# Message pass: who issues the store of a block's rows, and what the mask's load waits for

## The diff under test

SyncE now issues the store of the rows. In the turn for the pair n, n+1 it issues the two loads of totals, then the stores of blocks n-7 and n-6, each once ScalarE's copy is done, and then the mask's load. The mask's load waits for the spreading of the mask of block n-3 alone (`s_dec`), no longer for that block's scan. ScalarE keeps the copy and loses the wait and the issue. The last seven stores follow SyncE's loop; in the turns that would name a block before the first there is none.

```diff
             def mask_load(p, i, u):
                 if u % 2:
                     return
-                s_res.done(sp, p, i, u, back=U - 1)
+                (s_dec if p == MSG else s_res).done(sp, p, i, u, back=U - 1)
...
+            def rows_store(i, u):
+
+                s_rev.done(sp, MSG, i, u)
+                sp.dma_start(runs1_d.rearrange("(h n) c -> h n c", h=2)[:, bass.ds(blk(i, u) * BLK, BLK), :]
+                             .rearrange("h (p j) c -> p h (j c)", j=J),
+                             obuf_f[:, u * BLK:(u + 1) * BLK].rearrange("p (h q) -> p h q", h=2)).then_inc(s_out.sems[u], 16)
+
+            def message_moves(i):
+
+                for u in range(0, U, 2):
+                    attr_load(MSG, i, u)
+                    attr_load(MSG, i, u + 1)
+                    for n in (7, 6):
+                        if not (isinstance(i, int) and i * U + u < n):
+                            rows_store(i + (u - n) // U, (u - n) % U)
+                    mask_load(MSG, i, u)
...
-                    with sp.Fori(1, IT) as i:
-                        for u in range(U):
-                            if p == MSG:
-                                if u % 2 == 0:
...
+                    if p == MSG:
+                        message_moves(1)
+                        with sp.Fori(2, IT) as i:
+                            message_moves(i)
+                        for n in range(NB - 7, NB):
+                            rows_store(n // U, n % U)
+                    else:
...
                     .then_inc(s_rev.sems[u], 1)
-                s_rev.done(act, MSG, i, u)
-                act.dma_start(runs1_d.rearrange("(h n) c -> h n c", h=2)[:, bass.ds(blk(i, u) * BLK, BLK), :]
-                              .rearrange("h (p j) c -> p h (j c)", j=J),
-                              to.rearrange("p (h q) -> p h q", h=2)).then_inc(s_out.sems[u], 16)
```

More of the change, by code:

```diff
@@ L507, in _ @@
                         sp.dma_start(mid_i[:, :], dst[H:H + 1].rearrange("(a n) -> a n", a=1).broadcast_to([2, 1])).then_inc(s_mi, 16)
-                    with sp.Fori(1, IT) as i:
-                        for u in range(U):
-                            if p == MSG:
-                                if u % 2 == 0:
+                    if p == MSG:
[5 more added lines that the diff above has]
+                    else:
+                        with sp.Fori(1, IT) as i:
+                            for u in range(U):
+                                if p == SOFT:
                                     attr_load(p, i, u)
-                                    attr_load(p, i, u + 1)
                                     mask_load(p, i, u)
[L515 to L523, removed]
+                                    seed_work(p, i, u)
+                                elif u % 2 == 0:
+                                    for v in (u, u + 1):
+                                        seed_work(p, i, v)
+                                        attr_load(p, i, v)
+                                    mask_load(p, i, u)
                 if p == STAT:
```

## The computation

```python
total = _batchnorm(total @ fc_w.T + fc_b, bn1_w, bn1_b)
gate, core = jnp.split(total, 2, axis=1)
messages = jax.nn.sigmoid(gate) * jax.nn.softplus(core)
aggr = jax.ops.segment_sum(messages, dst, num_segments=N)
```

## The kernel as it stood

| what | value |
|---|---|
| median of 3 runs | 10569.1 us |
| profiled execution: its time, its span | 10570.14 us, 10568.4 us |
| stores of rows, first and last issue | 5387.4 and 6137.3 us, 196 of them |
| Exp of the logs (L1116) from 5500 to 6000 us | 129, so 3.88 us a block |
| busy from 5500 to 6000 us: VectorE, ScalarE, GpSimd, TensorE | 436.8, 403.4, 277.3, 211.3 us |
| DMA engines from 5500 to 6000 us | 61% busy, 202 GB/s |

### One profiled run, no edit

How to read it: one execution, slowest core, us unless ns; L and a number is a source line. 1 busy time by engine, 2 the same in 40 slices (tenths; PEclk the granted TensorE clock), 3 DMA queues, 4 the chain that set the end, 5 groups by cost and what they waited for, 6 DMA issues and landing times.

```text
span 10568.4 us, 124127 instructions
## 1 busy us (share of the span) xinstructions
PE 5527.7 (52%) x33901; PEld 4454.6 (42%) x33999; DVE 6613.1 (63%) x9196; ACT 2250.9 (21%) x3204; POOL 7100.7 (67%) x7048
## 2 busy tenths in 40 slices
PE   4666656459886666666644423333333434333333
PEld 3444444348885555445522213333333333333333
DVE  6777777789913555555578855555555555555555
ACT  1111111148700111111158821111111111111111
POOL 6777777626604777777755537777777577777774
PEclk8777787679997888888855555556556655556566
DMA  8777777524486777777756625555555355555552
GB/s 182 195 196 194 196 197 197 149 91 206 194 341 219 233 236 237 240 233 234 238 185 203 203 64 125 124 125 124 126 124 126 74 126 124 126 123 126 125 126 67
DMA packets 2347310, 1784.10 MB, mean 169 GB/s; under 512 B 1805829, under 2 KB 1977610, under 8 KB 2342282
## 3 DMA queue, kind: packets, MB, share of 16 engines
q1 hardware_dynamic: 774743, 879.12, 25.3%
q10 hardware_dynamic: 1356944, 617.91, 21.4%
q0 software_dynamic: 215456, 284.72, 11.7%
HBM read 921.34 MB, written 861.11 MB: 169 GB/s over the span
## 4 chain that ended last, share of the span: by engine, by line
POOL 53%; issue 22%; DVE 12%; PE 5%; ACT 4%; DMA 2%; ACTq 1%; SPq 1%; POOLq 0%; DVEq 0%
POOL arena L601 52%; DVE obuf L1894 3%; ACT arena L1116 2%; POOL feat L693 2%; PE ph L927 2%; PE pn L927 1%; DVE neg L1894 1%; DVE pos L1894 1%; ACT obuf L1086 1%; DMA arena<-in_x_dram,idx_src 1%; ACTq L1089 1%; ACT arena L1122 1%; DVE work L1437 0%; DVE arena L1476 0%; PE pn L763 0%
## 5 line engine op out<-in xcount | busy, mean ns | idle before, releaser
L601 POOL DMA_INDIRECT arena<-table_d,idx_src x3136 | 2959.0, 944 | 1123.4 <-issue 955.4
L765 PE MATMUL pn<-work,wblk 128*128 128x128 f32 x3136 | 1049.9, 438 | 2386.3 <-DMA arena<-table_d,idx_src 2386.3
L765 PEld LDWEIGHTS pn<-work,wblk 128*128 128x128 f32 x3136 | 838.0, 327 | 2525.6 <-issue 1844.9
L601 POOL DMA_INDIRECT arena<-in_x_dram,idx_src x1568 | 1495.7, 954 | 514.5 <-issue 469.4
L601 POOL DMA_INDIRECT arena<-tsrc_d,idx_src x1568 | 1479.5, 944 | 477.9 <-issue 477.9
L1378 DVE TENSOR_SCALAR idx_src<-src_all 128x8 int32 (+1 forms) x784 | 147.9, 190 | 2317.9 <-PE pn L766 1590.1
L766 PE MATMUL pn<-ident,arena 128*128 128x128 f32 x4704 | 1375.3, 392 | 0.0
L766 PEld LDWEIGHTS pn<-ident,arena 128*128 128x128 f32 x4704 | 1177.1, 306 | 0.0
L1476 DVE STREAM_TRANSPOSE arena<-work 128x512 f32<-128x512 f32 x1568 | 991.4, 680 | 98.2 <-DVE work L1437 98.2
L1437 DVE TENSOR_TENSOR_SCAN work<-keep,work,pn 128x512 f32<-128x512 bf16 x588 | 752.8, 1280 | 245.4 <-PE ph L778 200.9
L755 PE MATMUL pn<-work,weT 128*128 128x512 f32 x784 | 552.0, 794 | 663.3 <-DMA arena<-tsrc_d,idx_src 634.0
(11 more groups left out here) (402 smaller groups left out, 11166.3 us busy)
## 6 DMA issues: line engine op xcount, KB each, us to landing
runs_d<-arena ACTq DMA_DIRECT2D x2352, 192.0 KB
adj_d<-feat SPq DMA_DIRECT2D x37, 3136.0 KB, 10.8
seed_d<-nothing SPq DMA_DIRECT2D x392, 256.0 KB
arena<-seed_d SPq DMA_DIRECT2D x392, 256.0 KB, 6.8
attr<-in_edge_attr_dram SPq DMA_DIRECT2D x392, 256.0 KB
feat<-total_d SPq DMA_DIRECT2D x196, 512.0 KB
keep<-keep_d SPq DMA_DIRECT2D x588, 128.0 KB
feat<-adj_d SPq DMA_DIRECT2D x37, 1600.0 KB, 9.0
```

Source lines behind the costliest of these rows:

```text
L601: g.indirect_dma_start(out=to, out_offset=None, in_=table, in_offset=bass.IndirectOffsetOnAxis(ap=idx, axis=0))\
L765: mm(to, wblk[:, PNA.index(p), j, :], feat_to[u], start=True, stop=False, skip_group_check=True)
```

## On the chip

The kernel now needs 0.65% less time.

The changed kernel takes 10503.1 us (median of 4 runs, 10496.8 to 10504.2); the kernel before takes 10568.9 us beside it. The ratio is 0.9935, with a 95% interval from 0.9921 to 0.9949: 66 us less. The forecast was 35 us less, so the direction was right and the size about half.

What follows compares the result with a forecast made beforehand. ScalarE bounds the message pass at 3.88 us a block, then a chain through VectorE's cap and softplus at 3.70; 196 x (3.88 - 3.70), about 35 us saved from 10569, gives 10534 us, range 10502 to 10560.

Steps and rivals of the forecast that it cites:

- ScalarE sets the pace before: Message pass: ScalarE paces the 3.88 us blocks; moving wait and issue off it takes some 0.6 us of each block away.
- A second chain: Message pass: cap, Exp, Ln, softplus, cap of the next block, needing 3.5 to 3.76 us a block, close behind ScalarE.
- The loop's turn: ScalarE's loop in the message pass: its turn adds about 0.3 us every fourth block and should vanish in new slack.
- Softplus at 0.85 to 0.95 us: VectorE in the message pass: most softplus will probably run beside GpSimd at that length; 3.70 us a block was taken.
- its own bounds: The second chain's need in the message pass, 3.5 to 3.76 us a block, by softplus of 0.68 to 0.94 us.
- The mask's wait as a help for GpSimd's loads: Message pass: loads of totals go out earlier, GpSimd, waiting 222 of 500 us for them, follows VectorE's product instead.
- The strongest way to a slower kernel: Message pass: totals queued with stores reach GpSimd late, holding up the cap; 4.1 us a block, 10612 us; slower 0.08.
- Nothing moves ahead of the pass: Stages ahead of the message pass, and behind it: no change in time.

## Looking back

### Why the prediction had the direction right and the size too small

The main cause of the outcome: the store's wait and issue left ScalarE, which had paced the message pass at 3.88 us a block, and the pass then ran at the pace of the chain cap, Exp, Ln, softplus, which takes 3.51 us a block as long as softplus isn't held up by GpSimd. 196 times 0.37 us is 72 us; the pass became 70.9 us shorter, and the whole kernel 66 us faster (ratio 0.9935).

- **ScalarE sets the pace before, and the change takes about 0.6 us a block off it: right.** The idle time between its copy and its gate went from 0.66 us to none. With only the mask's wait changed and the store left on ScalarE, the kernel was no faster (ratio 1.0003), although GpSimd no longer waited for any load.

- **A second chain is close behind and takes over: right.** After the change the Exp waits 0.36 us in each block for VectorE's cap. With the cap placed ahead of softplus, which cuts that chain, the block fell from 3.51 to 3.20 us and the time by another 0.54%. The loop's turn on ScalarE vanished in the new slack, as forecast: the 3.51 us between two Exps and the 3.50 us average over 143 blocks agree.

- **Softplus at 0.85 to 0.95 us, since it would run beside GpSimd: wrong, and the step that failed.** The forecast put the new block at 3.70 us within bounds of 3.5 to 3.76. It read rightly that GpSimd would follow VectorE's product once loads came early, and that most softplus would run beside a scaling: 143 of 196 do. But it took "beside" for "slowed". What counts is how far the scaling has got. A softplus that starts 0.2 to 0.4 us into a scaling takes 0.97 to 1.06 us in the kernel before; those 143 start less than 0.1 us after the scaling and take 0.69, and it is GpSimd's scaling that is drawn out, from a mean of 1.09 us to 1.28, where it has time to spare. The block took 3.51 us, not 3.70: 196 times 0.19 is 37 us, which with the 35 us forecast is the 72 of the pass. The trace of before already held the answer: 12 softplus there start within 0.1 us of a scaling, and they take 0.71 us. The forecast looked at a few long softplus and not at when the scaling beside each had begun.

- **The range did not follow its own bounds.** The chain's lower bound, 3.5 us a block, gives 196 times 0.38, or 74 us less: 10495 us. The range stopped at 10502 us, and the result lies at that end of it, since softplus came out at its shortest.

- **The mask's wait as a help for GpSimd's loads: right in what it moves, but its worth was not seen.** The forecast counted the earlier loads as neutral or slightly harmful. With the store alone moved the kernel gained only 0.21% (ratio 0.9979, 3.77 us a block, softplus at 0.90 us), because GpSimd then starts whenever loads land, and 154 of 196 softplus were held up by a scaling under way. The pass took 743.2 us so and 691.5 us with both halves. Each half alone is worth little, 22.6 us and nothing; together they give 66 (by the ratios 0.21%, nothing and 0.65%, since the chips differ).

- **That it is the place of GpSimd's work and not the loads was shown from both sides.** Holding GpSimd's scaling back in the changed kernel, with all work and loads the same, brought softplus to 0.955 us, the block to 3.77 us and the gain down to 0.18% (ratio 0.9982). And leaving the loads late while GpSimd scaled only 64 of 512 columns brought softplus to 0.70 us and the block to 3.51 us. The two passes, 741.6 and 693.4 us, stand beside the changed kernel's 691.3.

- **The strongest way to a slower kernel, loads and stores in one queue making GpSimd late: it did not come about.** After the change no wait of GpSimd for a load of totals is left in the steady part of the pass, where it had been 222 of 500 us.

- **Nothing moves ahead of the pass: not contradicted.** It began 5.1 us later in the profiled execution after the change. Kernels with the same code ahead of it scatter by 11 us on one chip, so this is not shown to come from the change.

The Trainium skill, "SBUF — State Buffer", sections "Who interferes with whom" and "SBUF: two separate sides", states that a VectorE instruction with two SBUF inputs contends with a GpSimd instruction that reads SBUF, that the one that is first holds the shared ports for the whole of its instruction, and "Issue order, not op shape, decides who blocks." The traces agree in kind: softplus has two SBUF inputs and takes 0.69 or 1.06 us by how the two meet, and the loser's time is drawn out; a softplus that lost ended 0.53 to 0.54 us after the scaling did. By the recorded starts they differ in two points. In the changed kernel GpSimd's scaling is recorded 0.04 us ahead of softplus (5770.71 and 5770.75 us), and yet softplus is not held up. So by these records a lead of under 0.1 us does not count as being first. And with the cap placed ahead of softplus, the scaling is recorded 0.32 us ahead of softplus in 189 blocks and softplus takes 0.68 us all the same. There the scaling had begun under the running cap and took 1.57 us, so a recorded start does not say that the scaling was already getting on with its work; what held it was not tested apart.

### What to carry to other kernels

When an engine is relieved, the next bound can be a chain through several engines. Add it up with the shortest durations that the trace shows for each step, and for a step whose durations scatter, sort them by what another engine was doing at its start before an average is taken. VectorE and GpSimd working at the same time was no cost in itself here: softplus lost time only where a scaling was well under way, and waited for nearly all that was left of it. So it pays to start the work of the one that has slack together with the short operation of the one that has none (a lead under 0.1 us did no harm here), or under an operation of the latter that is already running. And a change that brings nothing alone, such as loads that come earlier, can be what makes another one pay in full.

### What the runs showed of the hardware that was not expected

- A softplus that began inside a running scaling and was held up ended 0.53 to 0.54 us after the scaling's end, in every kernel measured and whatever its start, with scalings of 512 columns and of 64.
- A 128x512 two-input operation on VectorE took 0.69 us with a GpSimd scaling that had started less than 0.1 us before it, 1.06 us when the scaling was 0.2 to 0.3 us old, and 0.94 to 0.96 us in the kernel with the scaling held back, where it was 0.8 us old or more. Beside a scaling that had begun under the running cap, 0.32 us before it, it took 0.68 us.
- In the changed kernel the first of GpSimd's two scalings of a block takes 1.81 us in most blocks, beside softplus and the cap, and the shortest scalings take 0.76 us; none of that reached the end, since from 5500 to 6000 us nothing waited for GpSimd.
- Moving 196 stores of 256 KB from ScalarE's queue into the queue of the loads, which then moves 224 GB/s where two queues moved 202, held up no load.
